# Sixteen-head cross attention on eight cores: scores and maxima of each head moved onto a 64-row half of the TensorE array

## The chip, the cores and the metric

The kernel runs on all 8 cores of one Trainium2 chip. The metric is the device time of the slowest core in microseconds (us). The cores do not talk to each other: each computes 64 rows of the result (256 query positions of one of two sequences are kept whole on every core until the last stage). Names of engines: PE is TensorE (PEld its weight loads), DVE is VectorE, ACT is ScalarE, POOL is GpSimd, SP is the queue that issues most transfers.

## What is computed

Two Perceiver layers over x (2 x 256 x 256) with a context of 4096 x 128 for each sequence. The stage that the change touches is the first, the cross attention with sixteen heads of 16 dimensions:

```python
Q = (x @ Wq.T).reshape(B, xN, 16, 16)              # x normalised, 256 queries
KV = (z @ Wkv.T).reshape(B, zN, 2, 16, 16)         # z: 4096 context rows
attn = softmax(einsum('bqhd,bkhd->bhqk', Q, K) * 16 ** -0.5)
x = x + (einsum('bhqk,bkhd->bqhd', attn, V).reshape(B, xN, 256) @ Wo.T)
```

Then come a state-space layer, a Fourier layer, a one-head cross attention over the same context, a sixteen-head self attention and a mixture of experts. All of these are the same before and after.

## The kernel before

Every engine has its own hand-written instruction list, and semaphores tie the lists together. An instruction list is worked strictly in order, so an instruction that waits holds up all that stand behind it on its engine.

**The prologue** (to about 55 us). `project_k` forms the keys of eight heads at a time; ACT rounds them to fp32r (`k_hi`, in `k_high`), DVE takes the remainder (`k_lo`, in `k_low`). Each product is made of three fp32r blocks (high x high, low x high, high x low). So a *stack* of rows holds the key parts: `k_stack` has three blocks of 32 rows, for the two heads of a pair together, and a row of ones. `q_stack` has the same three blocks for 2 x 256 columns: the first 256 columns hold head 0 in its 16 rows and zeros in the others, the last 256 hold head 1. The zeros come from a memset of all of `q_stack` on POOL. The last row of `q_stack` is the negated maximum of each query. Pair 0 is stacked from SBUF by SP (`stack_first_k`, three transfers for each quarter of the keys); all others go through DRAM (`store_k`, then `load_k`). While this goes on, PE alternates `max_unit(0, un)`, `project_v` and `project_k`.

**The passes** (55 to 252 us). There are eight, one for each pair of heads, with eight rounds each. A round of pass p holds on PE:
- four score matmuls (`scores(p, kt)`: 97 rows, 128 keys as weights, 512 columns for both heads), of the two key steps that the values of the *next* round need;
- two units of maxima of pair p+1 (`max_unit`: two matmuls of 512 keys each with 128 queries as weights, 96 rows), which DVE reduces;
- the values of two steps (`values`: 128 rows, 17 columns of weights, four 32-column tiles of the array at a time).

Scores go to PSUM banks 4 and 5, in the middle of a pass to one more (`score_banks`), and in the last pass to four. ACT takes the exponential of each bank (`probs`), which frees it. A unit of maxima takes two banks, and there are two such slots (banks 0 to 3); `max_unit` waits until DVE has reduced the unit before the last. The values accumulate in bank 6 or 7, by turns, and ACT copies them out (`o_raw`) while the next pass goes on.

**The turn.** In round 6 (`TURN_ROUND`) `max_turn` turns the maxima of the next pair into a row with four small matmuls, ahead of the values; DVE copies the row into `q_stack` (`max_row`), and the first scores of the next pass wait for it. Pass 0 has three units in each of its first two rounds; the last pass has none.

## Time and profile before

| | us |
|---|---|
| median of 3 runs | 440.32 (438.43 to 440.77) |
| the profiled execution | 440.18 |
| its span, core 1, the slowest | 438.4 |
| spans of the eight cores | 433.0 to 438.4 |
| mean granted TensorE clock | 0.975 to 0.992 of 2.4 GHz |

The time of an execution is the span of the slowest core and about 1.8 us around it. The page lists the busy time of each engine; a matmul's record is its whole way through the array, so records overlap and the distance between two starts tells what one costs.

### The profile page before, as it was taken

How to read it: one execution, taken by the hardware profiler on the slowest of the kernel's cores; microseconds unless marked ns; L12 is line 12 of the kernel's file. 1: busy time of each engine (PE TensorE's matmuls, PEld its weight loads, DVE VectorE, ACT ScalarE, POOL GpSimd, SP SyncE). 2: the span in 40 equal slices, each digit the busy share in tenths (PEclk: the TensorE clock that was granted, in tenths of full speed). 3: DMA queues.
4: the chain of work that ended last, by engine and by line, in shares of the span. 5: the costliest groups of instructions: out<-in, count | busy, mean ns of one | idle time of the engine just before them, and what ended most of it. 6: DMA issues, size and time to landing. Idle time of an engine off the chain costs nothing.

```text
span 438.4 us, 6957 instructions; the slowest of 8 cores (433.0 to 438.4 us)
## 1 busy us (share of the span) xinstructions
PE 407.8 (93%) x2660; PEld 262.6 (60%) x2660; DVE 298.6 (68%) x413; ACT 207.4 (47%) x397; POOL 75.0 (17%) x96
## 2 busy tenths in 40 slices
PE   1899999999999999999999998876999899999996
PEld 0456655555555555656554484433888898976453
DVE  3459977878787878788771167998568885841432
ACT  1353476776776767676778743111120542610400
POOL 3850004910000000000000003675100001600000
PEclk9999999999999999999999999899799999999999
DMA  7379995122977552222000079500190000073000
GB/s 192 112 203 298 235 322 172 53 72 59 279 181 197 141 167 63 73 73 72 2 1 1 0 244 347 226 1 0 36 348 1 1 0 1 1 227 158 0 1 6
DMA packets 15824, 50.07 MB, mean 114 GB/s; under 512 B 2720, under 2 KB 7088, under 8 KB 14640
## 3 DMA queue, kind: packets, MB, share of 16 engines
q1 hardware_dynamic: 15248, 49.11, 37.4%
q10 hardware_dynamic: 544, 0.52, 0.5%
q8 instruction: 21, 0.34, 0.3%
q14 instruction: 11, 0.09, 0.1%
HBM read 38.97 MB, written 8.98 MB: 109 GB/s over the span
## 4 chain that ended last, share of the span: by engine, by line
PE 79%; issue 9%; DVE 8%; ACT 1%; DMA 1%; POOL 1%; POOLq 0%; DVEq 0%; ACTq 0%
PE ps L695 77%; DVE h_st L1329 3%; DVE b_in L1323 2%; DMA X<-in_x 1%; DVE xn L1228 1%; PE ps L1165 1%; DVE mxp L1244 1%; ACT probs L586 1%; PE ps L711 1%; POOL rstd L444 0%; DVE stats L1219 0%; DVE k_lo L1238 0%; ACT k_hi L550 0%; ACT xnT L540 0%; POOL qm_lo L526 0%
## 5 line engine op out<-in xcount | busy, mean ns | idle before, releaser
L1244 DVE TENSOR_REDUCE mxp<-ps 128x1 f32<-128x1024 f32 x128 | 151.1, 1219 | 38.4 <-PE ps L695 37.3
L586 ACT ACTIVATE probs<-ps 128x512 f32<-128x512 f32 x256 | 138.2, 597 | 54.6 <-PE ps L695 53.8
L695 PE MATMUL ps<-q_stack,k_stack 97*128 97x512 f32 x256 | 87.5, 425 | 0.7 <-ACT probs L586 0.5
L695 PE MATMUL ps<-k_stack,q_stack 96*128 96x512 f32 x256 | 76.5, 410 | 1.2 <-DVE mxp L1244 0.9
L695 PE MATMUL ps<-probs,v_all 128*17 128x256 f32 x1024 | 67.7, 382 | 0.0
L695 PEld LDWEIGHTS ps<-q_stack,k_stack 97*128 97x128 f32 x256 | 43.5, 188 | 35.7 <-ACT probs L586 24.8
L695 PEld LDWEIGHTS ps<-k_stack,q_stack 96*128 96x128 f32 x256 | 46.9, 189 | 18.9 <-issue 4.8
L444 POOL TENSOR_TENSOR rstd<-mv,minus_half 128x2 f32<-128x2 f32 x6 | 4.4, 726 | 235.4 <-DVE mv L1222 235.4
L695 PEld LDWEIGHTS ps<-probs,v_all 128*17 128x17 f32 x1024 | 23.5, 96 | 33.6 <-ACT probs L586 10.6
L695 PE MATMUL ps<-hc,ident 128*128 128x256 f32 x64 | 22.8, 456 | 7.4 <-POOL hc L514 7.4
L514 POOL TENSOR_TENSOR hc<-h_st,c_bc 128x256 f32<-128x256 f32 x31 | 25.7, 848 | 20.0 <-DVE h_st L1329 19.3
L1329 DVE TENSOR_TENSOR_SCAN h_st<-a_dec,b_in 128x256 f32<-128x256 f32 x32 | 27.1, 885 | 0.6
L695 PE MATMUL ps<-ct_raw,w_kv 128*128 128x512 f32 x32 | 17.6, 660 | 8.6 <-DMA w_kv<-in_wkvT 7.3
L642 ACT ACTIVATE p<-p 128x512 f32<-128x512 f32 x16 | 10.1, 632 | 22.9 <-DVE p L1388 22.9
L695 PEld LDWEIGHTS ps<-hc,ident 128*128 128x128 f32 x64 | 10.6, 201 | 16.2 <-POOL hc L514 15.6
L624 ACT ACTIVATE c_bc<-ps 128x256 f32<-128x256 f32 x16 | 6.0, 384 | 27.9 <-POOL hc L514 25.4
L695 PE MATMUL ps<-p,ctxN 128*128 128x256 f32 x64 | 16.0, 380 | 1.2 <-ACT p L642 1.2
L1260 DVE RECIPROCAL xn<-ps 128x128 f32<-128x128 f32 x4 | 3.8, 951 | 18.9 <-PE ps L695 18.9
L695 PE MATMUL ps<-w_kv,ct_raw 128*128 128x256 f32 x64 | 15.8, 381 | 0.0
L695 PE MATMUL ps<-w,xT 128*64 128x512 f32 x64 | 14.6, 598 | 0.5 <-ACT xT L681 0.5
L500 POOL TENSOR_TENSOR ct_hi<-ct_raw,one_col 128x1024 fp32r<-128x1024 f32 x4 | 7.6, 1896 | 42.2 <-DMA k_parts<-k_lo 42.2
L1238 DVE TENSOR_TENSOR k_lo<-ps,k_hi 128x512 fp32r<-128x512 f32 x16 | 10.9, 686 | 5.8 <-ACT k_hi L550 5.8
(261 smaller groups left out, 535.6 us busy)
## 6 DMA issues: line engine op xcount, KB each, us to landing
w<-in_w SPq DMA_DIRECT2D x8, 2048.0 KB, 15.3
k_stack<-k_parts SPq DMA_DIRECT2D x84, 128.0 KB, 3.3
k_parts<-k_hi SPq DMA_DIRECT2D x8, 512.0 KB, 8.7
k_parts<-k_lo SPq DMA_DIRECT2D x8, 512.0 KB, 10.9
ct_raw<-in_ctxT SPq DMA_DIRECT2D x8, 256.0 KB, 8.4
w_all<-in_packed SPq DMA_DIRECT2D x1, 2012.0 KB, 11.3
k_stack<-k_hi SPq DMA_DIRECT2D x8, 128.0 KB, 2.4
rows<-in_rows SPq DMA_DIRECT2D x1, 1024.0 KB, 12.3
```

What stands on the lines that cost most here:

```text
L444: pool.tensor_tensor(rstd, mv[:, :, 1:2].rearrange("p h a -> p (h a)"), minus_half, ALU.pow).then_inc(s("ln_rstd"), 1)
L500: pool.tensor_tensor(ct_hi[:, part], ct_raw[:, part], one_col.to_broadcast([P, CK]), ALU.mult).then_inc(s("ct_parts"), 1)
L514: pool.tensor_tensor(hc[:, k % 4, :], h_st[:, k % 4, :], c_bc[:, n % 2, :], ALU.mult).then_inc(s("hc_ready"), 1)
L586: act.activation(probs[:, r % PRING, :], ps[:, score_bank(p, 2 * st + bk), :], ACT.Exp, scale=SCALE).then_inc(s("p_ready"), 1)
L624: act.activation(c_bc[:, n % 2, :], ps[:, 2 + n % 2, 0:L], ACT.Copy).then_inc(s("c_bc_ready"), 1)
L642: act.activation(p4[:, k % 4, :], p4[:, k % 4, :], ACT.Exp).then_inc(s("p4_ready"), 1)
L695: return pe.matmul(out, lhsT, rhs, start=start, stop=stop, skip_group_check=True)
L711: ins = pe.transpose(ps[:, bank + h, c * P:(c + 1) * P], xn[:, h, c * P:(c + 1) * P], ident)
L1238: dve.tensor_tensor(k_lo[:, un % NC, part], ps[:, 4 + half, :], f32(k_hi[:, un % NC, part]), ALU.subtract).then_inc(s("kl_done"), 1)
L1244: dve.tensor_reduce(mxp[:, p % 2, QT * j + qt, c:c + 1], ps[:, 2 * (un % 2):2 * (un % 2) + 2, :].rearrange("p a b -> p (a b)"), AX.X, ALU. ...
L1323: dve.tensor_tensor(b_in[:, n % 2, :, :], u, ps[:, n % 2, 0:L].unsqueeze(1).to_broadcast([P, KF, L]), ALU.mult).then_inc(s("b_used"), 1)
L1329: dve.tensor_tensor_scan(h_st[:, k % 4, :], a_dec[:, c, n:n + 1].to_broadcast([P, L]), b_in[:, n % 2, c, :], 0.0, ALU.mult, ALU.add).then_ ...
```

## The change

Each head gets its own half of the array. Head 0 of a pair has its stack in rows 0 to 48 of `k_stack` and `q_stack`, head 1 in rows 64 to 112: 16 rows high, 16 rows low, a row (32) of ones or of negated maxima, 16 rows. The zeros and their memset are gone, and `q_stack` has 256 columns for a pair.

A score tile is now one head with two key blocks (two matmuls of 49 rows and 256 columns into the two halves of a bank) where it was two heads with one key block. The number and size of the tiles that ACT sees are the same. A unit of maxima is 512 keys of both heads, one matmul for each head. `scores` puts a max matmul of the *other* head between the two matmuls of its tile. Score banks are 4, 5 and 6 in a ring throughout, the values have bank 7 alone, and the turn takes a slot of the ring of the maxima (`RING`), behind the values of its round. The max row is now used (as zeros) in the maxima too.

```diff
-RS = 3 * RP
-UNITS = NC * 2 * QT
+HP, ONE_ROW, RS = 64, 2 * DH, 3 * DH + 1
+UNITS = (S // PK) * QT
+SCORE_BANKS, PV_BANK = (4, 5, 6), 7
...
-            def scores(p, kt):
+            def scores(p, st, j, half=None):
+
+                g, r = tile_of(p, st, j), HP * j
+                if st == 0 and j == 0:
+                    pe.wait_ge(s("nm_row"), 2 * (p + 1))
+                if g >= 3:
+                    pe.wait_ge(s("p_ready"), g - 2)
+                for bk in range(2):
+                    kt = 2 * st + bk
+                    ins = mm(ps[:, score_bank(g), bk * L:(bk + 1) * L], k_stack[r:r + RS, p % 2, kt * P:(kt + 1) * P],
+                             q_stack[r:r + RS, p, :])
+                    if bk == 0 and half is not None:
+                        max_half(*half, 1 - j, last=j == 1)
+                ins.then_inc(s("s_ready"), 1)
...
+                ins = mm(ps[:, 2 * (at % 2) + j, :], q_stack[r:r + RS, p, qt * P:(qt + 1) * P],
+                         k_stack[r:r + RS, p % 2, c * PK:(c + 1) * PK])
...
             def values(p, st):
-                if st == 0 and p >= 2:
+                if st == 0 and p >= 1:
 
                     pe.wait_ge(s("o_evac"), p)
...
-                    if st == 2 and p >= 1:
-                        act.wait_ge(s("pv_done"), STEPS * p)
-                        act.activation(o_raw[:, p - 1, :], ps[:, 6 + (p - 1) % 2, 0:L], ACT.Copy).then_inc(s("o_evac"), 1)
+                        if st == 1 and j == 0 and p >= 1:
+                            act.wait_ge(s("pv_done"), STEPS * p)
+                            act.activation(o_raw[:, p - 1, :], ps[:, PV_BANK, 0:L], ACT.Copy).then_inc(s("o_evac"), 1)
...
             def stack_first_k(c):
                 sp.wait_ge(s("kl_done"), 2 * c + 2)
-                for blk, part in enumerate((k_hi, k_lo, k_hi)):
-                    sp.dma_start(f32(k_stack[blk * RP:(blk + 1) * RP, 0, c * CK:(c + 1) * CK]), f32(part[0:RP, c, :])
-                                 ).then_inc(s(f"ks_in0{c}"), 16)
+                for row, part in ((0, k_hi), (DH, k_lo), (ONE_ROW + 1, k_hi)):
+                    for j in range(2):
+                        r = HP * j + row
+                        sp.dma_start(f32(k_stack[r:r + DH, 0, c * CK:(c + 1) * CK]), f32(part[DH * j:DH * (j + 1), c, :])
+                                     ).then_inc(s(f"ks_in0{c}"), 16)
...
-            for part in (slice(0, 1), slice(1, NP)):
-                pool.memset(f32(q_stack[:, part, :]), 0.0).then_inc(s("q_zero"), 1)
+            pool.wait_ge(s("ln_xn"), QT)
...
+            act.wait_ge(s("q_hi_ready"), 1)
+            for row in (0, DH):
+                for j in range(2):
+                    r = HP * j + row
+                    act.dma_start(f32(q_stack[r:r + DH, 0, :]), f32(q_hi[DH * j:DH * (j + 1), 0, :])
+                                  ).then_inc(s("q0_in"), 16)
```

The order on the engines. First PE, a round in the middle of a pass, before (`q_stack,k_stack` are scores, `k_stack,q_stack` maxima, `probs,v_all` values):

```order
L695 MATMUL ps<-probs,v_all 17x256 x8
L695 MATMUL ps<-q_stack,k_stack 128x512 x2
L695 MATMUL ps<-k_stack,q_stack 128x512 x4
L695 MATMUL ps<-q_stack,k_stack 128x512 x2
L695 MATMUL ps<-probs,v_all 17x256 x8
```

and the same place now:

```order
L719 MATMUL ps<-probs,v_all 17x256 x8
L719 MATMUL ps<-q_stack,k_stack 128x256
L719 MATMUL ps<-k_stack,q_stack 128x512
L719 MATMUL ps<-q_stack,k_stack 128x256 x2
L719 MATMUL ps<-k_stack,q_stack 128x512
L719 MATMUL ps<-q_stack,k_stack 128x256 x2
L719 MATMUL ps<-k_stack,q_stack 128x512
L719 MATMUL ps<-q_stack,k_stack 128x256 x2
L719 MATMUL ps<-k_stack,q_stack 128x512
L719 MATMUL ps<-q_stack,k_stack 128x256
L719 MATMUL ps<-probs,v_all 17x256 x8
```

Eight matmuls of 512 columns have become four of 512 and eight of 256, so that twelve weight loads stand where eight stood. Next PE at the turn (round 6) now; `ident_r,nm` are the four matmuls of the turn:

```order
L719 MATMUL ps<-q_stack,k_stack 128x256
L719 MATMUL ps<-k_stack,q_stack 128x512
L719 MATMUL ps<-q_stack,k_stack 128x256 x2
L719 MATMUL ps<-k_stack,q_stack 128x512
L719 MATMUL ps<-q_stack,k_stack 128x256 x5
L719 MATMUL ps<-probs,v_all 17x256 x8
L719 MATMUL ps<-ident_r,nm 1x128 x4
L719 MATMUL ps<-k_stack,q_stack 128x512 x2
L719 MATMUL ps<-q_stack,k_stack 128x256
```

The turn has moved from ahead of the values to behind them, right in front of the scores that wait for its row, and one unit of maxima has moved behind it. Last SP in the prologue, from the first stacking to the first store of keys, now:

```order
L348 DMA k_stack<-k_hi 16x1024 x2
L348 DMA k_stack<-k_lo 16x1024 x2
L348 DMA k_stack<-k_hi 16x1024 x2
L397 DMA q_stack<-q_lo 16x256 x2
L348 DMA k_stack<-k_hi 16x1024 x2
L348 DMA k_stack<-k_lo 16x1024 x2
L348 DMA k_stack<-k_hi 16x1024 x4
L348 DMA k_stack<-k_lo 16x1024 x2
L402 DMA q_parts<-q_hi 128x2x256 x2
L402 DMA q_low<-q_lo 128x2x256
L340 DMA k_parts<-k_hi 128x1024
```

Every row of stacking has twice the transfers, and the first store of keys stands behind all of them; four transfers of `q_hi` have gone to ACT's queue.

## Rows read from the trace of the kernel before

**Rows 1.** The page, first part: span, then busy time by engine.
```profile
span 438.4 us, 6957 instructions; the slowest of 8 cores (433.0 to 438.4 us)
PE 407.8 (93%) x2660; PEld 262.6 (60%) x2660; DVE 298.6 (68%) x413; ACT 207.4 (47%) x397; POOL 75.0 (17%) x96
...
PE ps L695 77%; DVE h_st L1329 3%; DVE b_in L1323 2%; DMA X<-in_x 1%; DVE xn L1228 1%; PE ps L1165 1%; DVE mxp L1244 1%; ACT probs L586 1%; PE ps L711 1%; POOL rstd L444 0%; DVE stats L1219 0%; DVE k_lo L1238 0%; ACT k_hi L550 0%; ACT xnT L540 0%; POOL qm_lo L526 0%
```

**Rows 2.** Timeline of PE, one round: start us, us, what [idle before].
```profile
99.66 1.06 PE L695 MATMUL ps<-probs,v_all 128*17 128x256 f32 x16
100.65 0.73 PE L695 MATMUL ps<-q_stack,k_stack 97*128 97x512 f32 x2
101.22 1.09 PE L695 MATMUL ps<-k_stack,q_stack 96*128 96x512 f32 x4
102.15 0.63 PE L695 MATMUL ps<-q_stack,k_stack 97*128 97x512 f32 x2
102.71 0.63 PE L695 MATMUL ps<-probs,v_all 128*17 128x256 f32 x8
```

**Rows 3.** Timeline of DVE and ACT beside that round.
```profile
98.85 2.36 DVE L1244 TENSOR_REDUCE mxp<-ps 128x1 f32<-128x1024 f32 x2 [0.69 <-PE ps L695]
...
101.19 1.09 ACT L586 ACTIVATE probs<-ps 128x512 f32<-128x512 f32 x2 [0.57 <-PE ps L695]
```

**Rows 4.** First exponentials; first values of rounds 0 and 2 of pass 0, of pass 6.
```profile
56.19 4.37 ACT L586 ACTIVATE probs<-ps 128x512 f32<-128x512 f32 x7
...
60.80 1.06 PE L695 MATMUL ps<-probs,v_all 128*17 128x256 f32 x16
...
68.69 1.06 PE L695 MATMUL ps<-probs,v_all 128*17 128x256 f32 x16
...
212.04 1.06 PE L695 MATMUL ps<-probs,v_all 128*17 128x256 f32 x16
```

**Rows 5.** Timeline around the last turn: PE, ACT, DVE.
```profile
228.23 0.73 PE L695 MATMUL ps<-q_stack,k_stack 97*128 97x512 f32 x2
229.41 0.99 PE L695 MATMUL ps<-q_stack,k_stack 97*128 97x512 f32 x2 [0.45 <-ACT probs L586]
230.24 0.41 PE L695 MATMUL ps<-ident_r,nm 128*1 128x128 f32 x4
...
228.76 2.27 ACT L586 ACTIVATE probs<-ps 128x512 f32<-128x512 f32 x4 [0.56 <-PE ps L695]
...
230.69 0.68 DVE L1254 CAST q_stack<-ps 1x512 fp32r<-1x512 f32 x1 [1.70 <-PE ps L695]
```

**Rows 6.** Timeline of PE: matmuls of 256 columns, each with its weights.
```profile
373.77 0.28 PE L695 MATMUL ps<-k_lo,qm_hi 128*128 128x256 f32 x1
373.89 0.28 PE L695 MATMUL ps<-k_hi,qm_lo 128*128 128x256 f32 x1
```

**Rows 7.** Timeline of PE in the last pass, and ACT's copy there.
```profile
238.03 1.20 PE L695 MATMUL ps<-q_stack,k_stack 97*128 97x512 f32 x4
239.16 1.06 PE L695 MATMUL ps<-probs,v_all 128*17 128x256 f32 x16
...
235.19 0.39 ACT L590 ACTIVATE o_raw<-ps 128x256 f32<-128x256 f32 x1
```

**Rows 8.** Timeline of POOL and DVE at the start.
```profile
8.49 3.55 POOL L458 MEMSET q_stack<- 128x512 f32 x2
12.71 6.92 POOL L464 MEMSET k_stack<- 1x8192 f32 x1 [0.15 <-POOL ident_r L460]
...
8.59 4.12 DVE L1228 TENSOR_SCALAR xn<-X,mv,rstd 128x256 f32<-128x256 f32 x2 [0.83 <-POOL rstd L444]
```

**Rows 9.** Timeline of SP and ACT in the prologue.
```profile
22.93 0.57 SPq L335 DMA_DIRECT2D k_stack<-k_hi  x1
...
29.81 0.49 SPq L329 DMA_DIRECT2D k_parts<-k_hi  x1
...
36.39 0.60 ACT L550 ACTIVATE k_hi<-ps 128x512 fp32r<-128x512 f32 x1 [0.80 <-PE ps L695]
```

More of the change, by code:

```diff
@@ L130, in perceiver @@
         k_stack = place("k_stack", 2, S, dt=F32R)
-        q_stack = place("q_stack", NP, 2 * L, dt=F32R)
+        q_stack = place("q_stack", NP, L, dt=F32R)
+        cursor[0] += NP * L * 4
         v_all = place("v_all", KT, H, VW)
@@ L292, in turned_bank, with tile_of, score_bank, ring_of @@
             return 4 if pr < EP - 1 else 2 * (EP % 2)
-        def score_banks(p):
-            banks = []
-            for kt in range(KT):
-                if p == NP - 1:
-                    banks.append((4, 5, 0, 1)[kt % 4])
-                elif THIRD_FROM <= kt < THIRD_TO:
-                    banks.append((4, 5, 6 + (p + 1) % 2)[(kt - THIRD_FROM) % 3])
-                else:
-                    banks.append(4 + kt % 2)
-            return banks
-        SCORE_BANKS = [b for p in range(NP) for b in score_banks(p)]
-        def score_bank(p, kt):
-            return SCORE_BANKS[KT * p + kt]
-        def last_score(bank, r):
-            return max((n + 1 for n in range(max(0, r - KT), r) if SCORE_BANKS[n] == bank), default=0)
+        def tile_of(p, st, j):
+            return 2 * (STEPS * p + st) + j
+        def score_bank(g):
+            return SCORE_BANKS[g % 3]
+        RING = []
+        for pair in range(NP):
+            for unit in range(UNITS):
+                RING.append((pair, unit))
+                if pair >= 2 and unit == 0:
+                    RING.append((pair - 1, None))
+        RING.append((NP - 1, None))
+        def ring_of(p, un):
+            return RING.index((p, un))
+        def ring_free(engine, at):
+            if at >= 2:
+                pair, unit = RING[at - 2]
+                if unit is None:
+                    engine.wait_ge(s("nm_row"), 2 * (pair + 1))
+                else:
+                    engine.wait_ge(s("mx_used"), UNITS * pair + unit + 1)
+        def stack_counts(p):
+            return 16 * (6 + 4 * (p // 2) if p % 2 == 0 else 4 * (p // 2 + 1))
         def units_of(un):
-            return un // (2 * QT), (un // QT) % 2, un % QT
+            return un // QT, un % QT
         @block.sync
@@ L462, in _ @@
             pool.sem_inc(s("ident_ready"), 1)
-            pool.memset(f32(k_stack[RS:RS + 1, :, :]), 1.0).then_inc(s("ones_row"), 1)
-            pool.wait_ge(s("ones_row"), 1)
+            for j in range(2):
+                r = HP * j + ONE_ROW
+                pool.memset(f32(k_stack[r:r + 1, 1, :]), 1.0).then_inc(s("ones_row"), 1)
+            pool.wait_ge(s("ones_row"), 4)
             onezero(head_rows.rearrange("p (j d) -> p j d", j=2),
@@ L800, in gather_heads @@
                 pe.wait_ge(s("o_norm"), QT * g)
[L801 removed]
+                for sel, out in ((head_sum, ps[:, SUMS_BANK, L:2 * L]), (head_rows, ps[:, HEADS_BANK, 0:L])):
                     for k in range(GROUP):
@@ L812, in out_product, with next_scores @@
                         ins.then_inc(s("y1_ready"), 1)
-            def next_scores(p, st):
+            def next_scores(p, st, half=None):
                 if st < STEPS or p + 1 < NP:
-                    for bk in range(2):
-                        scores(p + st // STEPS, 2 * (st % STEPS) + bk)
+                    for j in range(2):
+                        scores(p + st // STEPS, st % STEPS, j, half)
             def heads_pass(p):
@@ L822, in heads_pass @@
                     units = units_at(p, rd)
[L823 to L831 removed]
+                    turn = p + 1 < NP and rd == TURN_ROUND
+                    paired = units[:1] if turn else units[:2]
+                    for i in range(2):
+                        next_scores(p, 2 * rd + 2 + i, paired[i] if i < len(paired) else None)
                     for st in (2 * rd, 2 * rd + 1):
                         values(p, st)
+                    if turn:
+                        max_turn(p + 1)
                     if p == NP - 1 and rd == GATHER_ROUND:
@@ L837, in heads_pass @@
                         out_product(0)
-                    for pair, un in units[2:]:
+                    for pair, un in units[len(paired):]:
                         max_unit(pair, un)
@@ L868, in _ @@
             pe.wait_ge(s("kl_done"), 2 * NPC)
-            pe.wait_ge(s("ones_row"), 1)
-            for kt in range(4):
-                scores(0, kt)
-                if 1 <= kt <= UNITS_AHEAD:
-                    max_unit(1, kt - 1)
+            pe.wait_ge(s("v_done"), VB)
+            for i in range(UNITS_AHEAD):
+                next_scores(0, i, (1, i))
             pe.wait_ge(s("pv_zero"), 1)
@@ L1265, in _ @@
             dve.memset(v_all[:, :, :, DH:VW], 1.0).then_inc(s("v_ones"), 1)
+            for j in range(2):
+                r = HP * j + ONE_ROW
+                dve.memset(f32(q_stack[r:r + 1, :, :]), 0.0).then_inc(s("nm_zero"), 1)
             dve.wait_ge(s("x_in"), 16)
```

171 lines of the change are left out of this document (83 added, 88 removed).

## The prediction

> **What bounds the kernel now.** I read the page first: PE is busy 93% of the span and heads the chain of waits with 77% at one line [rows 1]. That line is a helper, so I went to the timeline of a single round in the middle of the passes. From one start of the values to the next is 102.71 - 99.66 = 3.05 us (3.045 unrounded) [rows 2]. Inside it: values with the change of array tiling behind them 0.99; the first two scores 0.57; four maxima 0.93, so 0.233 each; two more scores and the change back 0.56. PE never pauses. The first 512-column matmul behind the values costs 0.57 - 0.235 = 0.335, 0.10 more than the others, as its weights are not loaded in advance. The values start 0.07 before the recorded end of the last score (102.15 + 0.63 = 102.78).
>
> DVE reduces two units one behind the other in 2.36, of which the last is 1.22, so one takes 1.14 and a round 2.28; it then waits 0.69 for PE. Two exponentials take 1.09, so one each 0.49, 1.97 a round [rows 3]. So PE bounds, and if it were free the round would be DVE's 2.28.
>
> From round 2 of pass 0 to the values of pass 6 are 212.04 - 68.69 = 143.35 us for 46 rounds [rows 4]; 46 x 3.045 = 140.1, so each of the six turns in it costs 0.55.
>
> **The round after the change.** The sum of columns on PE stays the same; the gain comes only from one head's scores running beside the other's maxima. Then a step costs 0.22 to 0.24 for each pair of neighbours in place of 0.47, and PE would need some 0.9 us less. But the order holds a chain that the old one did not feel. Four tiles are made in a round and there are three banks, so the fourth tile waits for the exponential of the first. This wait is seen before the change, in a round without maxima and two banks: the first score starts at 228.23, its exponential at 228.76, and the score that wants the bank back at 229.41 [rows 5], 1.18 after the first. The new first tile is no faster: its second matmul of 256 columns starts 0.10 + 0.12 = 0.22 behind the first (0.12 is the distance of 256-column matmuls [rows 6]) and lasts 0.28, ready at 0.50; exponential at 0.54, 0.60 long; bank free at 1.19. Then the fourth tile: 0.22 to its second matmul, 0.28 for that, less 0.07: values at 1.62, and 0.99 later the next round. The round is **2.61 us**, a gain of 0.435, not 0.9. DVE (2.28) and ACT (1.97) fit in.
>
> Whether two halves of the array overlap at all no row shows: the nearest row is the values, where 16 matmuls in four column tiles take 1.06 us [rows 2]; one behind the other at 0.12 at least they would take 1.9. So tiles of the array do run side by side here, by columns; I take it that they do by rows. Bounds: no overlap gives 12 matmuls, 0.10 + 8 x 0.118 + 4 x 0.235 = 1.98, less the last 0.118, plus 0.28 - 0.07 + 0.99 = 3.07 (a loss of 0.03); the other bound is DVE's 2.28, with the latencies of a slot 2.40. The Trainium skill (TensorE: Matmul & The Clock Gate, The mechanism) says that weights are loaded during a running matmul only where the row groups differ, and matmuls start and end in program order; a four-way row packing is given there as 3.07 times faster. By that the overlap is real, and the sum stays as above.
>
> **Counting the rounds.** With maxima from round 2 of pass 0 on: 6 (rest of pass 0) + 40 (passes 1 to 5) + 5 (pass 6) = 51. 51 x 0.435 = **-22.2 us**.
>
> **What it costs.**
> - *The turn*, behind the values and in front of the scores that need it. Four small matmuls 0.41 and the hand-over 0.04; then two copies of 256 in place of one of 512 at 0.68 [rows 5]: each between 0.34 (half) and 0.68, taken as 0.40; 0.05 to PE: 1.3 us in which PE does only one unit of maxima. DVE comes late out of it, and the second unit of the next round waits for its slot: it is freed 1.14 + 0.03 after the round starts, which pushes the last matmuls from 1.32 to about 1.54: 0.22. Before, all this cost 0.55.
> - *One bank for the values.* ACT's copy of the finished pass (0.39 [rows 7]) must wait for the last values of that pass, and stands in ACT's list ahead of the fourth exponential. The round in front of it has values until 2.88; copy at 2.92 to 3.31, fourth exponential, fifth at 3.75 in place of 3.37: the chain above is 0.38 late. Per pass 1.30 + 0.22 + 0.38 - 0.55 = 1.35; for passes 1 to 5 **+6.7**; pass 0, which has no copy, **+1.0**.
> - *Rounds without maxima.* These take 2.12 now: 239.16 - 238.03 = 1.13 and 0.99 [rows 7]. There four banks were in use, now three: the chain again gives 2.61. There are nine (the end of pass 6, and pass 7), with one turn (1.27) and one copy (0.38): 25.1. Before: eight of 2.12 and the one of the turn, from 228.23 - 0.99 to 230.24 + 0.41 - 0.07, 3.34: 20.3. **+4.8**.
> - *The beginning of the passes.* The first exponential starts at 56.19, the first values at 60.80 [rows 4]. With the new order the eighth tile waits for the fifth exponential: 56.19 + 4 x 0.49 + 0.60 + 0.05 = 58.8, values at 59.25: -1.55. The first two rounds have three units and took 68.69 - 60.80 = 7.89; DVE allows 3 x 1.14 = 3.42 each: -0.95. Together **-2.5**.
> - *Start-up.* The memset of `q_stack` on POOL (3.55) goes; the first normalisation beside it took 4.12 for two halves that need about 0.4 each, and now waits for it [rows 8]. But two memsets of 1 x 4096 (half of 6.92 each) now stand ahead of `rstd` on POOL, which they delay from just before 8.49 by about 0.7. The normalised rows come 2.7 earlier, net. ACT then issues four transfers before its next `k_hi`, 4 x 0.61 = 2.4 late (0.61: 11 transfers in 29.81 - 22.93 [rows 9]). About 0. The row memsets on DVE (2 x 2048 on one partition) may be held by POOL as the normalisation was; that would be up to +3.5.
> - *SP.* From the second quarter of the keys to the first store there are 21 issues in place of 11. They start at 21.7 (one issue fewer stands before them, and SP no longer waits some 0.6 for `q_hi`) and end at 21.7 + 12.8 = 34.5, where the first store began at 29.81: 4.7 late. ACT's ninth `k_hi` at 36.39 reuses the stored buffer [rows 9] and waited only for PE, so two stores, the second issued by 30.4, landed within 6.0. Now the second goes at 35.1 and lands by 41 at the latest: up to 4.7 late, and DVE and PE behind it, which both work without pause there. I take **+4.0** for the prologue as a whole, with 0 and 8 as its ends.
>
> In the prologue maxima and projections alternate, and the array's tiling now changes around most units. Behind and ahead of the values such a change costs 0.09 each [rows 2], plus the 0.10 for weights; up to 16 x 0.38 = 6.1, less 16 x 0.235 = 3.8 saved: +2.3 at most, in the +4.0. The Trainium skill (TensorEngine Tiling, Key Properties) states that changing the mode, not just the tile, drains TensorE; the 0.09 agrees.
>
> Sum: -22.2 + 6.7 + 1.0 + 4.8 - 2.5 + 4.0 = -8.2. Against the profiled 440.18 that is 432.0; the median of 440.32 is 0.1 from it. **432 us**.
>
> **Rivals.** The sum is 440.2 + 14.0 - 51 x (gain of a round), so it breaks even at 0.27, a round of 2.77.
> - *The weight loads queue up* (18%). Twelve loads of 128 columns a round, each exposed by 0.10 where nothing hides it; if one half's load can't go beside the other's, the first tile is ready at 0.60, and the fourth tile's second matmul starts at 0.32 behind its first: 1.29 + 0.32 + 0.21 + 0.99 = 2.81. Gain 0.235 a round: 442. For it: nothing shows loads by rows overlapping. Against: in the values 16 loads take no time of their own. The Trainium skill (TensorE: Matmul & The Clock Gate, LDWEIGHTS) gives columns / 1.2 ns, 107 for one: an estimate of 1.28 for twelve, which would be this rival.
> - *The halves don't overlap* (10%): 3.07 a round, 440.2 + 14.0 + 1.5 = 456, slower. One mechanism, deciding from 0.27 down: if the pitch of neighbours in different halves stays at 0.118 and 0.235, it is this.
> - *The chain of the three banks is looser than I think and DVE bounds* (8%): 2.40 a round and 421. DVE's idle 0.69 a round [rows 3] speaks for it, the 1.18 of [rows 5] against it.
> - *The prologue or the turn costs double* (12%): 437 to 441.
> - My forecast, 52%; its own range is 427 to 437.
>
> **Range and chances.** From 424 (towards the DVE case) to 447, which takes in the queued loads and leaves out most of no overlap. A measurement tells about 0.5%, 2.2 us, from no change. Faster: 52 + 8 + a third of 12, 0.64; within: half of the queued loads and a part of the costly prologue, 0.13; slower: the rest, 0.23.
>
> **What would show it.** Values to values 2.6 in passes 1 to 5 and in pass 7 as well; the wait of the fourth tile on ACT's exponential as PE's chief wait; DVE's idle time still there; max and score matmuls a few ns apart in start in different halves; some 1.3 us between the last values of round 6 and the next scores; `k_hi` in the prologue waiting for a store; first values at about 63, which is the 59.25 above and 4.0 for the prologue. Wrong I would be if a score beside a maximum still starts 0.12 or 0.24 behind it, or if the row memsets at the start hold DVE.

## The result, and the profile after

The changed kernel takes **458.08 us** (median of 10 runs, 454.15 to 462.15) against 440.61 of the kernel before (10 runs beside it, 438.43 to 442.22). The ratio is 1.038, 95% interval 1.034 to 1.042: slower by 3.8%, where 432 was forecast. The profiled execution of the changed kernel took 462.6 and is one of its slow ones (its cores' spans average 453.0, those of its eleven other executions 449.6); what is read from it below is therefore also read on its quieter cores.

First the page: the lines that answer to [rows 1], and the clock line of part 2 (tenths of full speed in 40 slices of the span).

```profile
span 460.9 us, 7514 instructions; the slowest of 8 cores (445.9 to 460.9 us)
PE 410.6 (89%) x2916; PEld 256.3 (56%) x2916; DVE 301.5 (65%) x423; ACT 202.2 (44%) x397; POOL 78.6 (17%) x97
...
PEclk9899987979995999998885669979599999999999
...
PE 64%; DVE 11%; issue 10%; ACT 7%; DMA 4%; SPq 2%; POOL 1%; ACTq 1%; POOLq 0%; DVEq 0%
```

PE should have lost some 0.9 us of work in each of 51 rounds and is busy as long as before (410.6 against 407.8). The reason is in the clock line (`PEclk`). The kernel before shows this:

```profile
PEclk9999999999999999999999999899799999999999
```

The passes lie between slices 6 and 24. Before, no slice there is under 9; after, ten are, down to 5 at the end. The granted clock by stretches of one core each says it more exactly. The columns are the stretch, its length, the busy time of PE, PEld, DVE, ACT and POOL with their counts, the granted clock, the DMA share and GB/s. The kernel before, from its first values to the last pass, and the last pass:

```profile
60.00:235.00 175.00, 174.17 (x1371) 100.39 (x1375) 135.75 (x124) 122.71 (x230) 16.99 (x8) 1.00 0.40 109
235.00:252.00 17.00, 16.46 (x172) 8.13 (x164) 2.40 (x4) 14.27 (x30) 0.00 (x0) 1.00 0.00 1
```

The changed kernel, all passes, and the last pass by itself (core 0, the slowest):

```profile
67.00:273.00 206.00, 187.81 (x1787) 102.92 (x1785) 138.69 (x135) 132.12 (x257) 16.93 (x8) 0.84 0.33 88
243.50:270.00 26.50, 24.66 (x169) 12.66 (x172) 2.40 (x4) 12.60 (x26) 0.00 (x0) 0.56 0.00 1
```

and its passes on core 5, the fastest, with the stretch of passes 1 and 2 in which that core kept its clock:

```profile
67.50:258.80 191.30, 172.35 (x1785) 95.47 (x1784) 138.37 (x134) 131.70 (x257) 16.94 (x8) 0.93 0.35 93
93.00:117.00 24.00, 21.43 (x236) 12.16 (x237) 20.86 (x21) 17.96 (x36) 0.00 (x0) 1.00 0.36 99
```

The granted clock in the records is either 1.0 or 0.5 of full speed, 2.4 or 1.2 GHz; so a mean of 0.84 over 206 us is 2 x 0.16 x 206 = 66 us at 1.2 GHz. No core of the kernel before has any of it in the passes. The eight cores of the changed kernel have 31 to 68, on average 49.5, counted from the first scores of pass 0 to the last values; 47.7 of it lie behind the first values.

**Where the clock is full, the round is as computed.** PE of core 5, one round, to be held against [rows 2]:

```profile
125.64 1.06 PE L719 MATMUL ps<-probs,v_all 128*17 128x256 f32 x16
126.62 0.38 PE L719 MATMUL ps<-q_stack,k_stack 49*128 49x256 f32 x1
126.63 0.50 PE L719 MATMUL ps<-k_stack,q_stack 49*128 49x512 f32 x1
...
127.82 0.50 PE L719 MATMUL ps<-k_stack,q_stack 49*128 49x512 f32 x1
128.25 1.06 PE L719 MATMUL ps<-probs,v_all 128*17 128x256 f32 x16
```

A maximum of 256 columns and a score of 512 start 0.01 us apart in different halves, and values to values is 128.25 - 125.64 = 2.61. DVE and ACT beside it, which answer to [rows 3]:

```profile
127.40 2.36 DVE L1276 TENSOR_REDUCE mxp<-ps 128x2 f32<-128x1024 f32 x2 [0.27 <-PE ps L719]
...
127.17 2.06 ACT L610 ACTIVATE probs<-ps 128x512 f32<-128x512 f32 x4 [0.55 <-PE ps L719]
```

DVE's wait has shrunk from 0.69 to 0.27 a round. The four exponentials of a round now stand in one row of 2.06, one behind the other: they are the chain that was forecast.

**Where the clock is half, it is not.** PE of core 1 in the last pass, which answers to [rows 7]:

```profile
244.61 0.79 PE L719 MATMUL ps<-q_stack,k_stack 49*128 49x256 f32 x2 [0.26 <-ACT probs L610]
245.34 1.91 PE L719 MATMUL ps<-probs,v_all 128*17 128x256 f32 x16
```

Sixteen matmuls of the values take 1.91 in place of 1.06, and such a round 4.04 in place of 2.61. What PE does before such a stretch is seen on any core. In a plain round it waits 0.23 for an exponential. In the turn it also waits over half a microsecond for DVE's copy and 0.4 for DVE's maxima. Core 5, at full clock, through the turn of pass 1:

```profile
110.13 0.50 PE L719 MATMUL ps<-q_stack,k_stack 49*128 49x256 f32 x2 [0.23 <-ACT probs L610]
110.56 1.06 PE L719 MATMUL ps<-probs,v_all 128*17 128x256 f32 x16
111.55 0.40 PE L719 MATMUL ps<-ident_r,nm 128*1 128x128 f32 x4
111.88 0.50 PE L719 MATMUL ps<-k_stack,q_stack 49*128 49x512 f32 x2
112.91 0.38 PE L719 MATMUL ps<-q_stack,k_stack 49*128 49x256 f32 x1 [0.52 <-DVE q_stack L1289]
...
114.16 0.50 PE L719 MATMUL ps<-k_stack,q_stack 49*128 49x512 f32 x1 [0.41 <-DVE mxp L1276]
...
114.83 1.06 PE L719 MATMUL ps<-probs,v_all 128*17 128x256 f32 x16
```

The two intervals of the turn are 110.56 to 114.83, 4.27, and 2.97 behind it: 7.24 for two rounds.

Where the clock falls can be read round by round. On the eight cores 30 stretches of half clock begin behind the first values: 24 of them in the two intervals of a turn, four where pass 2 waits for its keys, two in round 3 of the last pass. Seven cores enter the passes at half clock. None begins in another of the rounds 1 to 5, and up to pass 6 no core has any half clock in rounds 2 to 5 apart from that wait for keys, though PE is idle for 0.13 to 0.23 in each of them. Core 2, the plain rounds of pass 1, its turn, and what follows:

```profile
94.80:107.80 13.00, 12.26 (x140) 6.90 (x138) 11.90 (x12) 10.26 (x21) 0.00 (x0) 1.00 0.22 66
107.80:112.20 4.40, 3.46 (x39) 1.88 (x42) 3.29 (x5) 2.33 (x6) 0.00 (x0) 1.00 0.45 101
112.20:115.60 3.40, 3.40 (x27) 1.99 (x25) 1.87 (x3) 1.94 (x5) 0.00 (x0) 0.50 0.99 325
```

PE is busy 94% of the plain rounds and 79% of the turn, and the clock falls behind the turn. Kernels 2 to 4 below bear on this.

**The prologue.** The start and the middle of it, from the chain that ended last and the timelines of DVE, ACT and SP (core 0); they answer to [rows 8] and [rows 9]:

```profile
7.37 1.41 DVE L1253 TENSOR_SCALAR mv<-mv 128x2 f32<-128x2 f32 x1
9.68 0.74 DVE L1259 TENSOR_SCALAR xn<-X,mv,rstd 128x256 f32<-128x256 f32 x2 [0.90 <-POOL rstd L457]
...
15.79 2.72 ACTq L587 DMA_DIRECT2D q_stack<-q_hi  x4
18.55 1.08 ACT L568 ACTIVATE k_hi<-ps 128x512 fp32r<-128x512 f32 x2 [2.80 <-issue]
...
20.02 4.58 PE L719 MATMUL ps<-ct_raw,w_kv 128*128 128x512 f32 x6 [3.18 <-DVE k_lo L1269]
...
33.93 0.50 SPq L340 DMA_DIRECT2D k_parts<-k_hi  x1
...
40.46 0.60 ACT L568 ACTIVATE k_hi<-ps 128x512 fp32r<-128x512 f32 x1 [4.31 <-DMA k_parts<-k_lo]
```

The normalised rows are there at 10.42 in place of 12.71. Then ACT issues the four transfers of the queries ahead of its next `k_hi`, and PE stands for 3.18. SP's first store goes out at 33.93, and `k_hi` waits 4.31 for a store.

### The profile page after: what moved, and what is told of

The parts are those of the page before. It is cut to its first block, busy times and chain, and to the rows that moved or that the text cites. A ratio compares the mean times of both kernels' runs of the same rounds, so it can differ in the third digit from the quotient of the medians.

```text
span 460.9 us, 7514 instructions; the slowest of 8 cores (445.9 to 460.9 us)
## 1 busy us (share of the span) xinstructions
PE 410.6 (89%) x2916; PEld 256.3 (56%) x2916; DVE 301.5 (65%) x423; ACT 202.2 (44%) x397; POOL 78.6 (17%) x97
## 4 chain that ended last, share of the span: by engine, by line
PE 64%; DVE 11%; issue 10%; ACT 7%; DMA 4%; SPq 2%; POOL 1%; ACTq 1%; POOLq 0%; DVEq 0%
PE ps L719 62%; ACT probs L610 6%; DMA k_stack<-k_parts 3%; DVE h_st L1366 3%; DVE mxp L1276 2%; DVE b_in L1360 2%; SPq L348 2%; DMA k_parts<-k_lo 1%; DVE q_stack L1289 1%; PE ps L1196 1%; DVE q_stack L1303 1%; ACTq L587 1%; PE ps L735 1%; DVE k_lo L1269 0%; ACT k_hi L568 0%
## 5 line engine op out<-in xcount | busy, mean ns | idle before, releaser
L1276 DVE TENSOR_REDUCE mxp<-ps 128x2 f32<-128x1024 f32 x128 | 151.1, 1221 | 28.8 <-PE ps L719 27.9
L610 ACT ACTIVATE probs<-ps 128x512 f32<-128x512 f32 x256 | 133.3, 603 | 65.0 <-PE ps L719 64.9
L719 PE MATMUL ps<-q_stack,k_stack 49*128 49x256 f32 x512 | 106.0, 341 | 14.5 <-ACT probs L610 6.5
L719 PE MATMUL ps<-k_stack,q_stack 49*128 49x512 f32 x256 | 97.5, 507 | 8.5 <-DVE mxp L1276 6.8
L719 PEld LDWEIGHTS ps<-q_stack,k_stack 49*128 49x128 f32 x512 | 71.6, 214 | 60.1 <-ACT probs L610 40.0
L719 PE MATMUL ps<-probs,v_all 128*17 128x256 f32 x1024 | 81.1, 443 | 0.0
L719 PEld LDWEIGHTS ps<-k_stack,q_stack 49*128 49x128 f32 x256 | 46.2, 203 | 23.0 <-issue 11.1
L719 PE MATMUL ps<-ct_raw,w_kv 128*128 128x512 f32 x32 | 21.2, 780 | 10.5 <-DMA w_kv<-in_wkvT 7.0
L532 POOL TENSOR_TENSOR hc<-h_st,c_bc 128x256 f32<-128x256 f32 x31 | 25.8, 849 | 20.2 <-DVE h_st L1366 17.5
L1366 DVE TENSOR_TENSOR_SCAN h_st<-a_dec,b_in 128x256 f32<-128x256 f32 x32 | 27.1, 886 | 0.6
L666 ACT ACTIVATE p<-p 128x512 f32<-128x512 f32 x16 | 10.0, 632 | 22.9 <-DVE p L1425 22.9
L568 ACT ACTIVATE k_hi<-ps 128x512 fp32r<-128x512 f32 x16 | 9.5, 597 | 18.6 <-PE ps L719 11.5
L719 PEld LDWEIGHTS ps<-ct_raw,w_kv 128*128 128x128 f32 x32 | 6.6, 238 | 18.1 <-issue 11.0
```

What stands on the lines that cost most here:

```text
L532: pool.tensor_tensor(hc[:, k % 4, :], h_st[:, k % 4, :], c_bc[:, n % 2, :], ALU.mult).then_inc(s("hc_ready"), 1)
L568: act.activation(k_hi[:, un % NC, half * PK:(half + 1) * PK], ps[:, 4 + half, :], ACT.Copy).then_inc(s("k_hi_ready"), 1)
L610: act.activation(probs[:, g % PRING, :], ps[:, score_bank(g), :], ACT.Exp, scale=SCALE).then_inc(s("p_ready"), 1)
L666: act.activation(p4[:, k % 4, :], p4[:, k % 4, :], ACT.Exp).then_inc(s("p4_ready"), 1)
L719: return pe.matmul(out, lhsT, rhs, start=start, stop=stop, skip_group_check=True)
L1276: dve.tensor_reduce(mxp[:, p % 2, :, qt, c:c + 1], ps[:, slot:slot + 2, :], AX.X, ALU.max).then_inc(s("mx_used"), 1)
```

## The experiments

Each ran with the kernel before on the same chip (440.6 to 441.0 there). The table has the median, its ratio to before with the interval, and from the profiled execution the mean over the eight cores of: the first values, the time from the first values to the start of the last, and the time at half clock between the first scores of pass 0 (2.8 to 5.5 ahead of the first values) and the last values.

```
                        median   ratio (95%)            first   first to  half clock
                        us                              values  last      in passes
before                  440.6    1                       59.3   190.5       0
after                   458.1    1.038 (1.034-1.042)     67.9   198.5      49.5
1 same half             513.7                            68.2   228.8      81.9
2 fill in last pass     450.3    1.024 (1.019-1.029)     67.2   189.6      26.4
3 four banks            444.3    1.009 (1.005-1.013)     67.6   184.5      24.8
4 turn ahead            451.1    1.026 (1.016-1.036)     68.2   185.3      20.9
5 store early           453.6    1.027 (1.023-1.031)     62.2   198.4      47.3
6 before, 49 rows       592.4                            64.7   319.7     291.8
7 fixes of 3, 4, 5      433.1    0.982 (0.980-0.985)     62.5   179.3      15.8
8 fixes, split values   416.1    0.940 (0.933-0.947)     60.6   162.9       7.2
9 split values alone    439.0    0.994 (0.990-0.998)     66.2   175.3      20.1
10 late weights alone   455.2    1.032 (1.021-1.042)     68.5   194.2      40.5
```

**1. The maxima in the half of the scores beside them**, so that nothing can run side by side.

```diff
-                        max_half(*half, 1 - j, last=j == 1)
+                        max_half(*half, j, last=j == 1)
```

> The maximum of a head is put beside the scores of the same head, so that both want the same half of the array; everything else is as in the changed kernel (458.1 us). If the halves run side by side and that is worth what I worked out, the rounds go from 2.61 to about 3.0 and the 51 rounds cost 20 us; as PE then has no gaps, its clock should fall less often in the middle passes, which gives back up to 6: 470 to 478. If the overlap were worth nothing, 458.

513.7 us (491.74 to 517.51, so far apart that only its rounds are read closely). Where the clock is full, the round is 155.33 - 152.26 = 3.07, exactly the bound for no overlap (core 0):

```profile
152.26 1.06 PE L719 MATMUL ps<-probs,v_all 128*17 128x256 f32 x16
153.25 0.39 PE L719 MATMUL ps<-q_stack,k_stack 49*128 49x256 f32 x2
...
154.67 0.38 PE L719 MATMUL ps<-q_stack,k_stack 49*128 49x256 f32 x1 [0.22 <-ACT probs L610]
...
155.33 1.04 PE L719 MATMUL ps<-probs,v_all 128*17 128x256 f32 x14
```

So the overlap of the halves is shown, and it is worth 0.46 a round. My 470 to 478 was still 36 us too low, because here the clock was half for 17 to 154 us of the passes, by core. Here too no stretch of half clock begins in rounds 1 to 5 of passes 0 to 6, but on some cores the stretches that begin in a turn now last into these rounds or through a whole pass. That was the first sign that the clock has to do with how much of the array works at a time.

**2. Idle work in the last pass**: one more 512-column matmul for each score tile, in the other half, into a bank that is written anew right after. It adds work whose result nobody uses.

```diff
+                    if bk == 0 and half is None and p == NP - 1:
+                        o = HP * (1 - j)
+                        mm(ps[:, (2 if st < 2 * OUT_ROUND + 4 else 0) + j, :], q_stack[o:o + RS, p, 0:P],
+                           k_stack[o:o + RS, p % 2, 0:PK])
```

> The last pass has no maxima; here every score tile of it gets one idle matmul of 512 columns in the other half, whose result nobody reads (extra work, the output is the same). Theory A, that the clock falls to half speed in the last pass because PE has gaps there: the rounds of that pass go from 4.04 to 2.61 in spite of the added work, granted clock 1.0 there, 447 to 451. Theory B, that the clock falls for another reason (what happened in the turn before, the power of all cores): rounds at 4.0 or above, 458 to 462.

450.3 us, and the kernel with more work is the faster one by 7.8. Its last pass on core 1:

```profile
243.64 1.06 PE L719 MATMUL ps<-probs,v_all 128*17 128x256 f32 x16
...
245.82 0.38 PE L719 MATMUL ps<-q_stack,k_stack 49*128 49x256 f32 x1 [0.22 <-ACT probs L610]
...
246.25 1.06 PE L719 MATMUL ps<-probs,v_all 128*17 128x256 f32 x16
```

The last pass takes 17.6 for its first six intervals in place of 21.7 to 28.0, at 2.61 a round, with no half clock on any core. PE still waits 0.22 for ACT. So the 4.04 of the last pass was the clock, not the order or the banks. Why the added matmuls keep it up is not settled by this kernel: they fill half of PE's idle time there (0.45 a round at full clock, now 0.22) and they also put the other half of the array to work.

**3. Four banks in the last pass**, where the maxima need none; the heads' sums then go to two others.

```diff
...
-            return SCORE_BANKS[g % 3]
+            last = tile_of(NP - 1, 0, 0)
+            return SCORE_BANKS[g % 3] if g < last else (4, 5, 0, 1)[(g - last) % 4]
...
```

> The last pass has four score banks (4, 5, 0, 1) as the kernel before had, with the banks of the gathering as before. If three banks are what makes its rounds 2.61 at full clock where they were 2.1, they go to 2.1 and PE has fewer gaps, so the clock stays up too: 444 to 448. If the clock falls all the same, rounds of 3.3 to 3.6 and 453 to 456.

444.3 us: 13.8 less from one pass. Its rounds without gathering take 1.96 to 2.41 (2.12 to 2.24 in the kernel before), PE has no idle time in them, and the pass is at full clock on all eight cores. Its score matmuls use 49 rows as in the changed kernel and nothing was added, so in this pass taking out the waits was enough.

**4. The turn ahead of the values of its round**: PE turns the maxima while the values are still to do, and DVE's copies lie beside the values.

```diff
-                    for st in (2 * rd, 2 * rd + 1):
-                        values(p, st)
                     if turn:
                         max_turn(p + 1)
+                    for st in (2 * rd, 2 * rd + 1):
+                        values(p, st)
```

> The turn goes back ahead of the values of its round, so that DVE copies the row while PE works on the values. The three intervals around the turn, 2.61 + 4.26 + 2.97 = 9.8 at full clock, should come to about 8.8, seven times: -7 us; and if the half-clock spells of the middle passes come from the gap of the turn, they go, for another 3 to 5: 446 to 451. If the spells have nothing to do with the turn, 451.

451.1 us, at the upper end. Core 3, ahead of a turn and behind it:

```profile
106.68 0.40 PE L719 MATMUL ps<-ident_r,nm 128*1 128x128 f32 x4
107.01 1.06 PE L719 MATMUL ps<-probs,v_all 128*17 128x256 f32 x16
...
109.82 0.50 PE L719 MATMUL ps<-k_stack,q_stack 49*128 49x512 f32 x1 [0.73 <-DVE mxp L1276]
...
110.49 1.06 PE L719 MATMUL ps<-probs,v_all 128*17 128x256 f32 x16
```

The three intervals around a turn come down from 2.61 + 4.26 + 2.97 = 9.84 to 2.94 + 3.47 + 2.97 = 9.38 only: the wait for the copy is gone, and a longer one for DVE's maxima stands there. The rest is the clock. In the changed kernel passes 1 to 6 have 17.6 us at half clock, on average; here they have 2.7, of which 2.2 lie in pass 2 with its wait for keys. No stretch begins in a turn of passes 0 to 5, while the idle time of 0.13 to 0.23 is in every plain round as before. So it was the turn as it stood that cost the middle passes their clock, and not the small wait of every round. Core 3, nearly all of its passes:

```profile
68.00:240.00 172.00, 154.61 (x1725) 87.49 (x1724) 137.64 (x134) 128.94 (x251) 16.93 (x8) 1.00 0.36 103
```

PE is idle for a tenth of it and keeps its full clock. Core 3 has no half clock in its passes and ends at 428.6; core 6, with the same instructions, has 44 us and ends at 452.5. The kernel's time is that of its slowest core, so it pays for the unluckiest one.

**5. Each quarter's store as soon as the next quarter is stacked**, in SP's list.

```diff
+                store_k(0, c - 1)
...
-            for c in range(NC):
-                store_k(0, c)
+            store_k(0, NC - 1)
```

> In the changed kernel SP issues the first store of keys behind all the stacking. Here each quarter is stored right behind the stacking of the next one. If ACT's wait of 4.3 us for the stored buffer is what SP's order costs, it goes, and the first scores come 3 to 4 us earlier than at 63 to 65: 454. If the prologue is late for the half-clock spells and the tiling changes instead, the first scores stay at 62 or later: 457.

453.6 us. `k_hi` no longer waits for a store (core 3):

```profile
39.88 0.60 ACT L568 ACTIVATE k_hi<-ps 128x512 fp32r<-128x512 f32 x1 [0.89 <-PE ps L719]
```

The first values come 5.7 earlier, 62.2. Part of that may be the clock: the time at half clock ahead of the first scores falls with the wait, from 8.5 to 2.6. The passes are what they were, 198.4 with 47.3 at half clock, so they don't lose their clock through this wait of the prologue.

**6. The kernel before, with 49 rows** in its score and maxima matmuls in place of 97 and 96. It leaves out part of the dot products and the subtraction of the maxima, so other numbers pass through the array, and changes no instruction's columns, order or waits.

```diff
-                    ins = mm(ps[:, 2 * (un % 2) + hf, :], q_stack[0:RS, p, q0:q0 + P], k_stack[0:RS, p % 2, k0:k0 + 512])
+                    ins = mm(ps[:, 2 * (un % 2) + hf, :], q_stack[0:49, p, q0:q0 + P], k_stack[0:49, p % 2, k0:k0 + 512])
...
-                mm(ps[:, score_bank(p, kt), :], k_stack[0:RS + 1, p % 2, kt * P:(kt + 1) * P], q_stack[0:RS + 1, p, :]
+                mm(ps[:, score_bank(p, kt), :], k_stack[0:49, p % 2, kt * P:(kt + 1) * P], q_stack[0:49, p, :]
```

> The kernel before (440.6) with nothing changed but the number of rows of its score and max matmuls, 49 in place of 96 and 97: part of the dot products and the subtracted maximum are left out. Order, columns, banks and waits are those of before, so PE has no more gaps than before. Theory A, that the clock fell only because PE has gaps: rounds of 3.05, no half-clock spell in the passes, 441. Theory B, that matmuls on few rows by themselves make the clock fall: spells in the passes with rounds of 4.9, 455 to 500.

592.4 us (590.66 to 596.53), beyond both. The passes of core 0, and its maxima and values in a round:

```profile
64.00:405.00 341.00, 340.74 (x1536) 177.37 (x1528) 137.11 (x127) 135.65 (x255) 16.90 (x8) 0.50 0.18 49
```

```profile
101.83 1.91 PE L695 MATMUL ps<-k_stack,q_stack 49*128 49x512 f32 x4
...
104.52 1.91 PE L695 MATMUL ps<-probs,v_all 128*17 128x256 f32 x16
```

PE has no idle time (340.74 of 341.00) and stays at 1.2 GHz for the whole of it; 5.55 a round in place of 3.05. All eight cores lose the clock within 8 us of their first values, where the kernel before keeps it, and have 171 to 341 us at half clock in one piece. My theory that only pauses cost the clock is refuted: matmuls of 49 rows, one at a time, run at half clock on a PE that is not idle, with the columns and the order at which 97 rows keep the full one. But few rows don't hold the clock down for good. It comes back on core 4 in the turn of pass 3, on core 2 in that of pass 5 and on five others in round 2 of the last pass, where the heads are gathered. Core 4 then keeps it to the end, at 3.03 for a round with its maxima. A stretch of that:

```profile
240.00:340.00 100.00, 98.96 (x807) 56.63 (x806) 62.71 (x71) 71.17 (x140) 0.72 (x1) 1.00 0.22 72
```

**7. The three fixes of 3, 4 and 5 together.**

> Changed kernel with four banks in the last pass, the turn ahead of the values and the early stores together. If their gains add up: 458.1 - 13.8 - 7.0 - 4 = 433. If the half-clock spells only move elsewhere when one cause is taken away: 438 to 442.

433.1 us (431.54 to 433.56), faster than before by 1.8%, and the 433 expected: the three add up. Behind pass 0 the half clock left is that at the keys of pass 2, 4.7 us on average, though PE is idle in the plain rounds as before. The last pass is at full clock on all eight cores.

**8. These three, the values split** (two tiles, one step of values, two tiles, one step; not in the last pass), **and the broadcast rows loaded behind pass 4.**

```diff
                     for i in range(2):
                         next_scores(p, 2 * rd + 2 + i, paired[i] if i < len(paired) else None)
+                        if turn and i == 1:
+                            max_turn(p + 1)
+                        if p < NP - 1:
+                            values(p, 2 * rd + i)
```

> As e7, and the values of a round are split: two score tiles, the values of one step, two tiles, the values of the other; so the fourth tile comes 1.5 us behind the first and no longer waits for the first one's exponential, at the price of one more change of tiling (0.2 to 0.3). Also one part of the later weights (the broadcast rows) is loaded three passes later, so that pass 2 does not wait for keys. Rounds of 2.44 in place of 2.61: 51 x 0.17 = 8.7 below e7, 424 to 427, and 2 less for pass 2. If the change of tiling costs more than 0.3, no gain over e7.

416.1 us (411.81 to 418.24), 6% faster than the kernel before and 8 under the 424 to 427 that I expected. The passes of core 0, and two half rounds:

```profile
60.50:220.80 160.30, 158.29 (x1792) 84.55 (x1790) 141.12 (x136) 136.93 (x260) 16.96 (x8) 1.00 0.45 121
```

```profile
100.55 0.63 PE L728 MATMUL ps<-probs,v_all 128*17 128x256 f32 x8
101.11 0.38 PE L728 MATMUL ps<-q_stack,k_stack 49*128 49x256 f32 x1
...
103.05 0.63 PE L728 MATMUL ps<-probs,v_all 128*17 128x256 f32 x8
```

With two exponentials always finished while values run, PE doesn't wait for a bank: a round takes 2.44 (2.50 here) and PE is busy 158.3 of 160.3 us, at full clock. On six of the eight cores 0 to 7 us of the passes are at half clock, on the other two 24; all of it is in pass 0. A turn's two rounds take 5.6 in place of 7.2; that was not in my sum.

**9. Splitting the values alone.**

> Only the order inside a round of the changed kernel: two score tiles with their maxima, one step of values, two score tiles, one step of values (the last pass as it was). At full granted clock the version with all fixes ran its rounds in 2.44 instead of 2.61 us, so some 40 rounds give 7 us: 451. Theory A, that a round without idle time of TensorE also keeps the granted clock longer: fewer microseconds at half clock than the 31 to 68 of the changed kernel, and 440 to 448. Rival, that the clock falls only at the beginning, the turns, the stall on the keys in pass 2 and in the last pass, which are all still there: 449 to 453, with as much half clock as before.

439.0 us (434.57 to 450.44), 19 less than the changed kernel, by one change of order, and a little under the 440 to 448 of theory A. Core 1 goes through all passes without losing the clock:

```profile
62.80:230.20 167.40, 159.25 (x1788) 85.24 (x1790) 141.16 (x136) 137.18 (x260) 16.96 (x8) 1.00 0.42 116
```

A pass at full clock takes 20.8 in place of 22.9; passes 0 and 6 save less, 1.8 and 0.9, so the seven save 13.3. Half clock goes from 49.5 to 20.1. The turn is shorter as well, 6.04 in place of 7.24, with 0.53 of idle time in place of 1.26, so this kernel can't tell whether the plain rounds or the turn had cost the clock; kernel 4 got to 20.9 by the turn alone. The last pass, whose order is untouched, is at full clock on six of eight cores.

**10. The broadcast rows loaded behind pass 4, alone.**

> Only the load of the broadcast rows, the own tokens and their numbers moved behind the loads of pass 4. Both theories: the wait for the keys of pass 2 (0.5 to 5.5 us by core in the changed kernel) goes. Theory A, that the stall is also what the granted clock falls behind in passes 2 and 3: no half clock in these passes, and 445 to 452. Rival, that the clock falls there anyway: 453 to 457.

455.2 us (451.26 to 458.08), inside the rival's figures; the 2.9 below the changed kernel are no more than the scatter of its runs. In the changed kernel one wait in pass 2 is for the keys (waits of core 0 between 120 and 148):

```profile
PEld ps L719 <- DMA k_stack<-k_parts: 2.0, 1, 2.0
```

It is gone, and the passes are 4.3 shorter; but 41 us at half clock stay, in the turns of passes 2 and 3 too. The stall was not what the clock mostly fell behind.

## Why the prediction was wrong

By its own steps, in us, means over the cores against the kernel before:

- **The round, 2.61.** Measured 2.61 to 2.62, with the chain through the exponentials as its cause and DVE's wait still there. Kernel 1 puts no overlap at 3.07, also as worked out. The rivals of queued weight loads (2.81), of no overlap and of DVE as the bound (2.40) are out. So this term was right at full clock, 51 x 0.435.
- **The turn and the one bank of the values.** A pass was to take 8 x 2.61 + 1.35 + 0.55 = 22.78; it takes 22.92. One reading was off: pass 0 was said to have no copy, but ACT copies its values too, at 93.04 on core 5, and the round there takes 2.97 as in the other passes.
- **Rounds without maxima.** 2.61 each at full clock, as said. Two rounds of the last pass also gather the heads, which the sum left out: 3.48 and 3.68, before 2.98 each. With them the six intervals are 17.6 in kernel 2. In the changed kernel itself the plain ones took up to 4.04.
- **The passes as a whole.** My terms for them are -22.2 + 6.7 + 1.0 + 4.8 - 0.95 = -10.65, or 190.5 - 10.65 = 179.9. At full clock the measured intervals add up to 24.6 for pass 0, 5 x 22.92, 22.6 for pass 6 and 17.6: 179.4. Measured were 198.5. The step that failed is one that the prediction never wrote down: **it took every duration at the granted clock of the kernel before.** At half clock a round of 2.61 takes 4.04, so the 47.7 us at half clock behind the first values hold about 47.7 x (1 - 2.61 / 4.04) = 16.9 of loss. 179.4 + 16.9 = 196.3, and the remaining 2.2 are for the most part the wait for the keys of pass 2, which cost its round 1.6 on average.
- **The prologue.** First values were to be 59.3 + 4.0 - 1.55 = 61.8 and came at 67.9. SP's order was the right mechanism, but kernel 5 makes it 5.7, over the "up to 4.7". The start, taken as 0, cost 2.3 (first maxima at 29.4 against 27.1): the early normalisation gained 2.3 and the four transfers in ACT's list more than took it back. I had priced them at 2.4, but they stand in front of a `k_hi` that PE waits for. The rest, about 2, lies with the tiling changes and what is left of the half clock there (2.6 us in kernel 5), which I can't separate; 0.4 of it is that first scores to first values came down by 1.1 and not by 1.55. The row memsets on DVE took 1.76 each and were not held.
- **Behind the passes**: 186.5 against 185.8.

The forecast was -8.2. To it come 18.6 from the passes, 6.1 from the first values and 0.7 from the rest: +17.2, and the medians are 17.5 apart. That match is partly luck: the 17.2 is for the mean core of the profiled execution. Over the eleven other executions the mean core takes 449.6, 13.9 more than before, and the slowest stands 6.4 above the mean where it stood 3.1 above it before. The miss in the prologue alone would have left the kernel at about 438, a little faster than before; the clock made it slower. I had looked for the rivals that end slower only in the array and the waits.

**What the runs show of the clock.** Four things.

1. *It falls at the turns, not in the plain rounds with their small wait.* In none of the kernels 1 to 5 and 7 to 10, nor in the changed one, does a stretch of half clock begin in rounds 1 to 5 of passes 0 to 6, except where pass 2 waits for its keys. They begin around the first values, at the turns and in the last pass. Kernel 4 moves the turn, and up to pass 5 none begins there any more.
2. *In the last pass a fourth bank was enough to keep it.* With three banks PE is idle 0.45 in each round of 2.61, and all eight cores have half clock there; with four (kernel 3) it is not idle, and none has. Three banks alone don't bring the clock down each time: in kernels 4 and 9, where most cores enter this pass at full clock, four and six of them keep it throughout.
3. *With fewer rows at work it falls where it did not before, and takes longer to come back.* With 97 rows the clock stayed at 1.00 at PE's few waits, 0.38 in round 1 of pass 0 and 0.45 at the last turn. With 49 rows one at a time (kernel 6) it fell on every core within 8 us of the first values and stayed down for 171 to 341 us. In the changed kernel, with two halves at work together, every fall in the turns of passes 0 to 5 was over before round 1 of the next pass; in kernel 1, with the same rows and no overlap, 13 of 17 lasted into that round or longer.
4. *Nothing in the trace of before had warned of it.* I read the PE without a pause as "PE bounds" and not as a condition of its speed.

The Trainium skill (TensorE: Matmul & The Clock Gate, A second HAM failure mode: psum-queue depth-cycling) tells of a kernel that rotates through its banks, pauses a little between groups of matmuls and so falls back and forth between the two clocks. The last pass of the changed kernel, with three banks and then four, agrees. The rounds 1 to 5 of the other passes do not: they rotate through the same three banks, PE is idle for 0.13 to 0.23 in each, and in passes 1 to 6 they kept 1.00 apart from the wait for keys.

**Still open.** What spares the clock in the turn of kernel 4, where PE's idle time in the two long rounds is 1.06 in place of 1.26. Why one core keeps its clock and another loses it with identical instructions (kernel 4: 428.6 and 452.5). Why a turn or the gathering gave kernel 6 its clock back, why 49 rows then kept it, and whether the numbers that kernel 6 computes with, as well as its rows, have a part in it. Rows padded to the whole half of the array were not tried.

## What to carry to other kernels

A change that puts fewer rows of the array to work and adds waits of TensorE has to be costed twice: at full granted clock, and with a part of the time at half, which here was a quarter of the passes and more than the whole gain. Look first at the places that differ from the average round (here the turn, the last pass and a late load): the turn moved ahead of the values took out more than half of the half clock. When work is made to overlap, look next at who hands back the banks: moving half of the values between the tiles took out that wait and brought a pass from 22.9 to 20.8 at full clock. And before an engine's list gets more transfers, see what stands behind them; one order in SP's list was worth 4.5 us in the time and 5.7 in the first values.

## What the runs showed of the hardware

- Two 64-row halves of TensorE run a 256-column and a 512-column matmul with starts 0.01 us apart; a round of twelve such, with twelve loads of 128 columns of weights, is not held up by the loads (2.61, where the rival of queued loads gave 2.81). By the Trainium skill (TensorE: Matmul & The Clock Gate, LDWEIGHTS), columns / 1.2 ns, one such load is an estimate of 107 ns; the trace records 0.18 us for one and has those of two halves beside each other, at 126.62 and 126.63 on core 5.
- The granted clock can fall when fewer rows are used: the same program at 97 rows had 1.00 in the passes, at 49 rows 0.50 for 171 to 341 us of them by core, 440.6 against 592.4 us. The same 49 rows had 1.00 in the last 33 of the 64 rounds of core 4.
- A PE that is idle for 0.13 to 0.23 in each round of 2.61 kept a clock of 1.00. A turn with 1.26 of idle time in two rounds was followed by half clock on some cores and not on others.
- More work can take less time: kernel 2 adds a matmul to each score tile of one pass and is 7.8 us faster.
- A 128x2 TENSOR_SCALAR on DVE took 1.41 beside a memset on POOL and ended 0.04 behind it (8.78 and 8.74), where the one before the change took 0.17 with nothing on POOL beside it.
